# Flat slot orders, an earlier x and spread-out first moves in a cross-attention and expert kernel

**Profiler page.** The page is one execution under the profiler, slowest core; times in us unless marked ns, Lnnn a source line. Parts: engine busy times, 40 slices in busy tenths (PEclk is TensorE's granted clock), DMA queues, the critical chain, the costliest instruction groups (busy, mean ns, idle before and its releaser), DMA issues.

```text
span 794.6 us, 23592 instructions
## 1 busy us (share of the span) xinstructions
PE 757.5 (95%) x10293; PEld 391.2 (49%) x10293; DVE 614.1 (77%) x903; ACT 513.9 (65%) x987; POOL 93.7 (12%) x109
## 2 busy tenths in 40 slices
PE   7789999999999999999999999999999989888996
PEld 5444344444444544444454444444544423777995
DVE  4597998889998898989888988898888800776440
ACT  3463677777777778787677777776678797201321
POOL 4366400000001000000000000001000000202452
PEclk9899999999999999999999999999999999999999
DMA  8445815000001000000010000000000002970121
GB/s 280 118 116 134 200 47 189 20 5 23 3 22 55 22 3 22 2 22 7 18 54 23 2 22 22 2 22 28 30 2 3 2 2 77 380 285 21 34 35 20
DMA packets 33917, 47.17 MB, mean 59 GB/s; under 512 B 4153, under 2 KB 28434, under 8 KB 33402
## 3 DMA queue, kind: packets, MB, share of 16 engines
q1 hardware_dynamic: 30234, 40.51, 16.5%
q0 software_dynamic: 1728, 2.38, 1.8%
q10 hardware_dynamic: 1856, 2.82, 1.1%
HBM read 33.58 MB, written 9.93 MB: 55 GB/s over the span
## 4 chain that ended last, share of the span: by engine, by line
PE 85%; DVE 6%; ACT 3%; issue 2%; DMA 2%; ACTq 1%; POOL 1%; DVEq 0%; POOLq 0%
PE psum L1126 43%; PE psum L1220 22%; PE psum L1367 4%; PE psum L1382 3%; DVE mx L1491 2%; PE psum L1172 2%; ACT p_ring L945 2%; PE psum L1050 2%; PE psum L1145 1%; DMA x_res<-in_x 1%; PE psum L1159 1%; PE psum L1165 1%; PE psum L1067 1%; DVE p_ring L1707 1%; PE psum L1325 1%
## 5 line engine op out<-in xcount | busy, mean ns | idle before, releaser
L945 ACT ACTIVATE p_ring<-psum 128x512 f32<-128x512 f32 x832 | 442.0, 602 | 140.8 <-PE psum L1126 138.5
L1491 DVE TENSOR_REDUCE mx<-psum 128x1 f32<-128x802 f32 (+1 forms) x512 | 486.1, 987 | 52.2 <-PE psum L1126 36.0
L1126 PE MATMUL psum<-q_st,k_st 101*32 101x512 bf16 x3328 | 276.5, 381 | 5.7 <-ACT p_ring L945 5.2
L1126 PE MATMUL psum<-k_st,q_st 99*32 99x401 bf16 (+1 forms) x3824 | 247.7, 335 | 1.5 <-DVE mx L1491 0.8
L1220 PE MATMUL psum<-p_ring,v_sb 128*32 128x512 f32 x1664 | 216.5, 593 | 0.0
L1126 PEld LDWEIGHTS psum<-k_st,q_st 99*32 99x32 bf16 x3824 | 94.1, 96 | 147.8 <-DVE mx L1491 57.3
L1126 PEld LDWEIGHTS psum<-q_st,k_st 101*32 101x32 bf16 x3328 | 88.6, 96 | 144.6 <-ACT p_ring L945 102.8
L1010 ACT ACTIVATE hT<-psum,b_sb 128x128 f32<-128x128 f32 x64 | 17.5, 380 | 81.4 <-PE psum L1367 81.4
L1220 PEld LDWEIGHTS psum<-p_ring,v_sb 128*32 128x32 f32 x1664 | 50.0, 110 | 26.1 <-ACT pv_sb L928 3.2
L759 POOL TENSOR_TENSOR ve<-mv,eps_sb 128x2 f32<-128x2 f32 x6 | 1.2, 194 | 456.9 <-DVE mv L1540 456.9
L1033 PE MATMUL psum<-ident 128*128 128x128 f32 x236 | 33.8, 298 | 2.4 <-POOL ident L657 1.9
(11 more groups left out here) (175 smaller groups left out, 543.3 us busy)
## 6 DMA issues: line engine op xcount, KB each, us to landing
k_st<-in_w SPq DMA_DIRECT2D x6, 1024.0 KB, 11.5
q_st<-qparts SPq DMA_DIRECT2D x84, 64.0 KB, 2.3
wslot<-in_w SPq DMA_DIRECT2D x4, 1024.0 KB, 10.3
k_st<-kparts SPq DMA_DIRECT2D x18, 208.0 KB, 4.5
qparts<-p_ring SPq DMA_DIRECT2D x6, 384.0 KB, 4.1
out_x<-x_res SPq DMA_DIRECT2D x4, 512.0 KB, 3.0
xn_rows<-xn SPq DMA_DIRECT2D x4, 512.0 KB, 3.3
q_st<-in_w SPq DMA_DIRECT2D x2, 1024.0 KB, 14.4
```

Of the source, the lines that this page charges most:

```text
L945: act.activation(p_ring[:, p_place(g, s), hh, :], st[:, ST_PLACE[n], :], ACT.Exp).then_inc(exp_done, 1)
L1126: ins = pe.matmul(place[lo:lo + HSLOT, :], weights[:, lo:lo + HSLOT], moving, start=True, stop=True)
L1491: dve.tensor_reduce(mx[:, t * HG + hh, half:half + 1], w[:, :, 0:HALF[half][1]], AX.XY, ALU.max) \
```

**Timings so far.**

| what | value |
|---|---|
| time before, median of 3 (lowest to highest) | 796.33 us (793.88 to 796.87) |
| the profiled execution's own time, and its span | 796.34 us, 794.6 us |
| TensorE (PE) busy | 757.5 us, 95% of the span |
| VectorE (DVE) busy | 614.1 us, 77% |
| ScalarE (ACT) busy | 513.9 us, 65% |
| GpSimd (POOL) busy | 93.7 us, 12% |
| share of the chain that ended last: PE, DVE, ACT, DMA | 85%, 6%, 3%, 2% |

**Computes.**

```python
# x: 2048 x 256, ctx: 1601 x 256, 16 heads of 16, 8 experts of 1024 with 128 tokens each
q, k, v = split(ln(x) @ Wq.T + bq), split(ctx @ Wk.T + bk), split(ctx @ Wv.T + bv)
scores = (q @ k.T * tau + delta[:, None, None, :]) / sqrt(16)
x = x + merge(softmax(scores) @ v) @ Wo.T + bo
y = ln(x)
G, I = top_k(softmax(y @ Wg.T).T, 128)          # for each expert, its 128 tokens
ex = y[I]
out = gelu(ex @ W1 + b1) @ W2 + b2
x = x + zeros.at[I].add(G[..., None] * out)
```

**Change tried.**

- The order of a slot is one flat string for each kind of slot (s a score unit, m a maxima unit, P a product with V, M, A, t, j, x, r the small ones), no longer bound to key tiles; ScalarE's copies and normalisations stand at numbered units.
- The first block of x is the first DMA of the SP queue, where it was the fourth on ScalarE's; ctx comes in three stretches of columns in place of two; blocks 1 to 3 of x and the late weights are asked for later.
- The twelve moves of the first K parts are split between SP (8) and GpSimd (4), and the high part of Q is moved by SP where ScalarE did it.
- The last bank of job 3 is a piece between maxima, and there are four pieces for each five maxima, where it was three for each four.
- The late tiles of V go to another PSUM place and are made between the first maxima of the second group, of which three (before: two) are made ahead of the first slot.
- 12 warm-up matmuls at the start in place of 17; a memset on GpSimd raises the semaphore after the first gather, where a plain increment did.

The diff, cut to its core (blank lines left out):

```diff
--- before.py
+++ after.py
@@ -56,20 +56,15 @@
 LAG = 2
 P1_USES = HG * TB * len(HALF)
...
-OPEN_EARLY = 2
-OPEN_STEPS = [3, 3, 3, 3, 3, 4, 3, 4, 4]
-assert len(OPEN_STEPS) == len(P1_STEPS) and sum(OPEN_STEPS) == P1_USES - OPEN_EARLY
-assert sum(P1_STEPS) == P1_USES - P1_EARLY and sum(EARLY_STEPS) == P1_EARLY
-assert len(P1_STEPS) + len(EARLY_STEPS) == KT
+OPEN_EARLY = 3
 SLOT_USES = P1_USES + 2
-POST = [(3, ("turn", 0)), (3, ("turn", 1)), (4, ("proj", 0)), (5, ("proj", 1)), (8, ("xnT", 0)), (8, ("xnT", 1)),
...
+POST_USES = 8
+COPY_AT = {"plain": 6, "post": 8, "end": 10, "last": 7}
+NORMALISE_AT = [26, 28, 30, 33]
+ROUTE_AT = 46
 HALVES = 2
 ITER_USES = G * SLOT_USES + POST_USES
...
 STORED_GROUPS = [(1,), (1,), ()] + [(0, 1)] * 6
-WARM_UP, WARM_FETCH = 17, 12
+WARM_UP, WARM_FETCH = 12, 12
 WARM_SEARCH, WARM_ROUND = 5, 5
...
 NEAR_JOBS = 3
+FIRST_BY_SP = (16 * 5, 16 * 3)
...
 PRO_USES = 1 + V_NEAR
 PRO_PARITY = PRO_USES % 2
-USE_V_LAST, USE_ROW, USE_OPEN, USE_V_LATE, USE_OPEN_REST = (P1_USES + i for i in range(5))
-A_USES = PRO_USES + USE_OPEN_REST + OPEN_EARLY - 1
+USE_V_LAST, USE_ROW, USE_OPEN = (P1_USES + i for i in range(3))
+A_USES = PRO_USES + USE_OPEN + OPEN_EARLY
 assert V_USES == V_NEAR + 2
@@ -149,63 +146,54 @@
...
-ORDER_FIRST = ("01P2u3u 0u1uP2u3u 01uPu23u 01uPu23 0u1uPu23u 0u123u 0uPu1uPu23u "
-               "01uPuu23 0uPu12u3 0u12uPu3 01u2uPu3 0uPu1u23u 01uPu23").split()
-ORDER_PLAIN = ("u01u2P3uu 01P23u 0u1Pu23 0u1uPu23u 01uP23u 0uP1u23u 01uPu2u3 "
-               "01uP2u3 0uP1u23 0u1uPu23 0uP1u23 0u1uPu2u3 01uPu23").split()
-ORDER_POST = ("0u1uPu2u3 01uPu23u 01u2u3Pu 0uP1u2u3 0uPuu1u23u 0P1u23u 0u12uP3 "
-              "0u12u3 0uPu1uPu23u 01u23uPuu 0u12uP3uu 0u12u3Pu 01uPu23").split()
-ORDER_END = ("u01u2P3uu 01P23u 0u1Pu23 0u1uPu23u 01uP23u 0uP1u23u 01uPu2u3 "
-             "01uP2u3 0uP1u23 0u1P23 0P123u 01P23 01P23").split()
-ORDER_LAST = ["012P3"] * (LAG + 1) + ["012P3u"] + ["012P3"] * (KT - LAG - 2)
...
+ORDER_FIRST = ("smssmssmsPmssmsPsmssmssmPmssmPmsmPmssmssmPmssmssmPmsmPmssmsmsssmsmssmPmssmssmPmsssmPmssmPmsssMsm"
+              "smPmssms")
+ORDER_PLAIN = ("msssmPsmssmPsmssAssmsmsPmsmsssmPmsssmsmPsmsmsPmssmPmssmssmPmssmsPmsmssPsmsmsssmPsMssmsmsPsmsmsss"
+              "msP")
+ORDER_POST = ("smsssmsmPmsssmPmsmsPmssmPmssAsmssmPmsssttsssmjsmssmsjsmPsmPmssmPmssxsmssmPmsmsPsxrssmsmsPMssmsrs"
+              "smsmsPmssmP")
+ORDER_END = ("smsmsssmsPssmsmsPmssmsPsmsAssmsmsPsmsmssPmsssmsmsPmssmsPmsmssPsmssmsPsmsmssPsssPsMssssPssP")
+ORDER_LAST = ("sssPssssPssssPssssPsAsssPssssPssssPssssPssssPssssPssssPssssPssssPs")
...
+def slot_order(**kind):
+    out, at = [], {c: 0 for c in "sPmMAtjxr"}
+    first_max = OPEN_EARLY if kind["first"] else P1_EARLY
+    for item in slot_tiles(**kind):
+        n = at[item]
+        at[item] += 1
+        if item == "s":
+            out.append(("score", (n // HG, n % HG)))
+        elif item == "P":
+            out.append(("pv", n - LAG))
+        elif item == "m":
+            n += first_max
+            out.append(("p1", n) if n < P1_USES and kind["rest"] else ("early", n - P1_USES))
+        else:
+            out.append(({"M": "mT", "A": "aT", "t": "turn", "j": "proj", "x": "xnT", "r": "route"}[item], n))
+    assert at["s"] == QK_UNIT and at["P"] == KT
+    assert at["m"] == (P1_USES - first_max if kind["rest"] else 0) + (P1_EARLY if kind["early"] else 0)
     return out
@@ -491,11 +483,11 @@
         @block.sync
         def _(sp):
             def load_x(i):
-                assert i
                 sp.dma_start(x_res[:, TB * i:TB * i + TB, :],
                              x[i * QB:(i + 1) * QB, :].rearrange("(t p) d -> p t d", p=P)).then_inc(in_x[i], 16)
+            load_x(0)
             sp.dma_start(tau_sb[:, :], tau.partition_broadcast(P)).then_inc(in_tau, 16)
             sp.dma_start(bk_sb[:, :], bk).then_inc(in_small, 16)
             sp.dma_start(bq_sb[:, :], bq).then_inc(in_small, 16)
...
+            sp.wait_ge(in_ctx_next, 32)
             load_x(1)
             sp.dma_start(bv_bc[:, :], bv.partition_broadcast(P)).then_inc(in_bv, 16)
             load_x(2)
-            load_x(3)
-            sp.dma_start(wo_sb[:, :, :], woT.rearrange("(c p) o -> p c o", p=P)).then_inc(in_late, 16)
-            sp.dma_start(wg_sb[:, :, :], wgT.rearrange("(c p) e -> p c e", p=P)).then_inc(in_late, 16)
-            sp.dma_start(bo_bc[:, :], bo.partition_broadcast(P)).then_inc(in_late, 16)
-            sp.dma_start(b1_sb[:, :, :], b1).then_inc(in_late, 16)
+            def load_late():
+                sp.dma_start(wo_sb[:, :, :], woT.rearrange("(c p) o -> p c o", p=P)).then_inc(in_late, 16)
+                sp.dma_start(wg_sb[:, :, :], wgT.rearrange("(c p) e -> p c e", p=P)).then_inc(in_late, 16)
+                sp.dma_start(bo_bc[:, :], bo.partition_broadcast(P)).then_inc(in_late, 16)
+                sp.dma_start(b1_sb[:, :, :], b1).then_inc(in_late, 16)
             def load_q(b, g):
                 rows = qparts[g, :, :, bass.ds(b * QB, QB)].rearrange("n (d h) q -> n d h q", h=HG)
...
             first_k(0, 0, part_hi)
             first_k(1, 0, part_hi)
             first_k(0, 1, part_mid)
-            first_k(1, 1, part_mid)
-            first_k(0, 2, part_lo)
-            first_k(1, 2, part_lo)
+            near_q(0, 0, part_hi, 3, q_first)
             store_job(0)
             store_job(1)
+            load_x(3)
             for part, made in enumerate((part_hi, part_mid, part_lo)):
                 near_q(1, part, made, 3, q_loaded[1])
             await_job(0)
             await_job(1)
             store_job(3)
             load_k(1)
...
+            def first_k(job, part, made):
+                pool.wait_ge(made, job + 1)
+                lo, n = job_columns(job)
+                for j, (of_k, _) in enumerate(PRODUCTS):
+                    if of_k == part:
+                        pool.dma_start(k_st[product_rows(j), 0:HG, lo:lo + n], parts[job][0:GR, part, 0:n]) \
+                            .then_inc(k_first_pool[job], 16)
             rstd_of(0)
             delta()
-            rstd_of(1)
             pool.wait_ge(d_chain, 5)
             pool.wait_ge(ones_rows, 1)
             pool.dma_start(dparts.rearrange("j (t k) -> t j k", k=P), dl_parts[:, :, :]).then_inc(d_stored, 16)
-            rstd_of(2)
+            rstd_of(1)
             pool.wait_ge(d_stored, 16)
             load_delta(slice(0, HG), k_delta)
-            rstd_of(3)
+            first_k(0, 2, part_lo)
+            first_k(1, 1, part_mid)
+            first_k(1, 2, part_lo)
+            rstd_of(2)
+            rest_of(NEAR_JOBS)
             pool.wait_ge(q_first, 16 * NPROD)
             load_delta(slice(HG, H), k_delta_rest)
-            for j in range(NEAR_JOBS, len(JOBS)):
+            rstd_of(3)
+            lo(NEAR_JOBS)
+            for j in range(NEAR_JOBS + 1, len(JOBS)):
                 rest_of(j)
                 lo(j)
...
                 if e == 0:
-                    pool.sem_inc(first_asked, 1)
+                    pool.memset(behind[:, :], 0.0).then_inc(first_asked, 1)
...
             act.dma_start(wk_sb, wkT.rearrange("(c p) o -> p c o", p=P)).then_inc(in_wk, 16)
-            for c in range(NC):
-                act.dma_start(ctx_sb[:, c, 0:2 * QB], ctxT[c * P:(c + 1) * P, 0:2 * QB]).then_inc(in_ctx, 16)
-            act.dma_start(x_res[:, 0:TB, :], x[0:QB, :].rearrange("(t p) d -> p t d", p=P)).then_inc(in_x[0], 16)
+            for k, landed in enumerate((in_ctx, in_ctx_next)):
+                for c in range(NC):
+                    act.dma_start(ctx_sb[:, c, k * QB:(k + 1) * QB], ctxT[c * P:(c + 1) * P, k * QB:(k + 1) * QB]) \
+                        .then_inc(landed, 16)
...
-                        act.wait_ge(k_first[before], 16 * NPROD)
+                        act.wait_ge(k_first[before], FIRST_BY_SP[before])
+                        act.wait_ge(k_first_pool[before], 16 * NPROD - FIRST_BY_SP[before])
                     elif before == 2:
@@ -909,17 +921,15 @@
             act.wait_ge(in_small, 32)
             act.wait_ge(tau_ready, 1)
             act.activation(bq_tau[:, :], bq_sb[:, :], ACT.Copy, scale=tau_q[:, 0:1]).then_inc(tau_ready, 1)
-            for what, i in ((full, 0), (hi, 0), (full, 1), (hi, 1), (turned_near, 0), (mid, 0), (mid, 1),
-                            (full, 2), (hi, 2), (mid, 2), (normalise, 1), (full, 3), (hi, 3), (turned_x, 1),
+            for what, i in ((full, 0), (hi, 0), (turned_near, 0), (full, 1), (hi, 1), (mid, 0),
+                            (full, 2), (hi, 2), (mid, 1), (mid, 2), (normalise, 1), (full, 3), (hi, 3), (turned_x, 1),
                             (normalise, 2), (mid, 3), (full, 4), (hi, 4), (normalise, 3), (mid, 4),
                             (full, 5), (hi, 5), (full, 6), (hi, 6), (mid, 5), (turned_x, 2), (turned_x, 3),
                             (mid, 6), (full, 7), (hi, 7), (mid, 7), (full, 8), (hi, 8), (mid, 8)):
                 if (what, i) == (full, 2):
                     act.wait_ge(tau_ready, 2)
```

(114 more changed lines are left out.)

**After the run.** The edit saved 2.4% of the run time.

The changed kernel took 777.06 us (median of 4 runs, 775.50 to 777.76) beside 796.12 us before (793.88 to 796.87): a ratio of 0.9764, 95% interval 0.9747 to 0.9781. The forecast was 789.5 us, with a range down to 784. Four later runs of the same program gave a median of 780.24 us (776.02 to 782.02), a ratio of 0.9792 (0.9755 to 0.9829); the spread of 6 us within one program is part of what follows.

A forecast was written before the change was run, and what follows sets the result against it. The prediction took TensorE's matmuls to bound the slots, and DMA and small engines the start. It summed 5 us (start), 1 (slot orders), 0.5 and 0.5 to 7 us of gain: 789.5 us, range 784 to 795.5.

The forecast's parts named there:

- A new order leaves the same columns to stream: In the 16 slots: TensorE is the bound, so reordering gains at most 0.2 us a slot, 0 to 3 us, 1 likely.
- The seam to the first slot and the last slots: TensorE idles 3.1 of 25 us before the first slot, 4.9 of 40 in the last: 0.5 us gain each.
- The start gives 5 us: Before the slots: earlier x, spread Q moves and a shorter TensorE wait overlap, taken as 5 us together.
- x 3 to 4 us earlier: At the start: the first x, landing at 11.33 us, should land 3 to 4 us earlier when asked for first.
- Q's moves spread: At the start: three of six moves of Q leave ScalarE's queue, about 0.66 us each to issue, gaining 1 to 2 us.
- most of a 4.15 us wait gone: After Q lands at 30.99 us: most of TensorE's 4.15 us wait for K parts or delta rows goes.
- An earlier start moves the stretch behind bodily: Between start and slots: TensorE and VectorE are busy 19.60 and 19.08 of 20 us, so nothing more is saved.
- The memset is worth under 0.5 us: After the first gather, on GpSimd: replacing the plain increment by a memset gains under 0.5 us.
- The rival, 800 us by GpSimd's K moves and stalls of VectorE's two places: GpSimd's K moves come last, VectorE's maxima places stall 0.5 us in each of 16 slots: 800 us; chance of slower 0.07.

**Why the prediction was wrong.**

The kernel went from 796.12 to 777.06 us. The main cause is the new order of units inside the slots: with the old orders put back into the changed kernel, and with them the old places of ScalarE's copies, it took 786.63 us, and its 16 slots took 590.4 us where the changed kernel's take 580.9. The forecast was 789.5 us, 7 us of gain where 19 came. (Its sum of 7 us, taken off the 796.33 us from which it started, gives 789.3.) In bold stands what the prediction said, in short, and behind it what came.

- **A new order leaves the same columns to stream; at most 0.2 us a slot, 1 us in all.** This is the step that failed. It took a chain of matmuls with 0.1% of issue for a TensorE at its limit. The slots gave 9.7 us: 0.4 to 0.8 us for a plain one, 0.9 for a post one. A matmul of 512 columns is drawn 380 ns long where the next starts 213 ns after it, so a wait of 0.1 us leaves no gap in the view. A score or maxima unit that finds its PSUM place taken starts 52 to 56 ns after the end of ScalarE's or VectorE's instruction, at every late start of slots 2 to 14 that does not follow a small matmul. In four slots the late starts add up to 5.96 us before (3.20 ahead of score units, 1.08 ahead of maxima units, 1.68 ahead of small matmuls) and to 3.46 after (2.15, 0 and 1.31): 2.50 us, for the 2.48 by which the four slots became shorter. With a shorter exponential (491 for 597 ns) the score units' delays nearly vanished from plain slots, and the difference of four slots between the orders fell from 2.53 to 1.53 us. The rest is put to VectorE's places and to the small matmuls of the post slot by the late starts found in the trace, and no run took them away by themselves. The page before held a hint: the weight loads of score units stood idle for 144.6 us, 102.8 of them ended by ScalarE. It is a hint at the place and not a price, as with the shorter exponential in the old order 90.5 us of such idle time stayed, most of it behind matmuls in flight. The Trainium skill, Perfetto Trace Analysis, section Tensor Engine Instruction (MATMUL, LD_WEIGHTS), says that the profiler estimates a matmul's end and does not observe it; the trace agrees, with 380 ns drawn and 213 ns from start to start. The Trainium skill, TensorE: Matmul & The Clock Gate, section "Step-by-step: what each phase is for", says that TensorE pulls weight loads ahead of matmuls in flight; the trace agrees where nothing is waited for, with loads that begin 171 or 217 ns ahead of their matmul, against 2 ns at a unit that waited for ScalarE.
- **The seam to the first slot and the last slots: 0.5 us each.** About the right size: the first slot became 0.5 us shorter, and the last two together about 1 us. They are part of the 9.7 us above, so the forecast had some 2 us in all for what gave 9.7.
- **The start gives 5 us: x 3 to 4 us earlier, Q's moves spread, most of a 4.15 us wait gone.** The mechanism was right, the size too small in the first profile: 7.9 us to the first exponential. VectorE first read x 5.6 us earlier, Q lay in place 1.9 us earlier, and the wait was 0.14 us. That wait was for the delta rows, whose load was issued at 31.27 us before and took 3.7 us to land. With their load alone put back behind x's third block in the changed kernel, the first maxima began at 35.45 us again (29.25 changed, 35.14 before) and the kernel took 784.73 us.
- **The clock had no term in the sum.** Before, the granted clock was 0.77 from 30 to 45 us, behind TensorE's wait, and 0.83 from 70 to 80; in the first profile after it was 1.00 in both. The same changed program, profiled again, met 0.67 from 30 to 45 us and reached its first exponential 5.6 us later (76.9 against 71.3 us); seven profiles of the changed start lie between 71.3 and 77.0. So the start is worth 2 to 8 us, by the execution. Why it differs stays open; the five warm-up matmuls that the change leaves out were not put back by any run.
- **An earlier start moves the stretch behind bodily and saves nothing more.** Nearly so: from the first maxima to the first exponential it was 44.1 us before, 42.1 after at a full clock, and 46.2 in the second profile after at the lower one.
- **The memset is worth under 0.5 us.** It was worth 2.4 us or more. From the last exponential to the end of the span, the seven profiles with the memset have 121.5 to 122.4 us, and the three without it 124.8 to 125.2; eight runs with the memset have a median of 777.7 us, eight without 780.9. Without it, VectorE's marking (2.29 us, two inputs in SBUF) starts 0.1 us ahead of GpSimd's gather, and the gather ends 1.00 us after the marking does: 3.18 us long in place of 1.13. Behind the long gather the granted clock also fell, to 0.91 or 0.92 over some 20 us in each of the three profiles without the memset; in the seven with it the clock was 1.00 there (no run parts this from the rest of the cost). The Trainium skill, SBUF — State Buffer, section Who interferes with whom, says that a VectorE instruction with two inputs in SBUF contends with a GpSimd instruction that reads SBUF, and that the order of issue decides which one blocks. This trace agrees for the gather that came second. It does not for a marking that came 0.02 us behind a gather: that one kept its 2.30 us.
- **The rival, 800 us by GpSimd's K moves and stalls of VectorE's two places**, did not come: GpSimd's moves of K end no wait in the chain, and the late starts of maxima units went from 7 in four slots to none.

The terms as measured by the two traces are 7.9 + 9.7 + 2.4 = 20.0 us of span, for 19.1 us between the medians.

**What to carry to other kernels.**

Read a TensorE that looks full by the starts of its matmuls, not by its gaps: compare start to start with the columns streamed, and use the idle time ahead of the weight loads to find who was waited for. Here 1.0 us of a plain slot's 35.4 lay in late starts, and an order of units that asks less often for a PSUM place just before its reader is done won over a third of it. A small wait that ends a start-up stage can cost more than its length, since the granted clock can fall behind it, and not in every execution: so time such a change in many runs, and read the clock of each before a difference of 1% is given to an edit. Before a small synchronising instruction is called free, see what it lets start beside its neighbour.

**What the runs showed of the hardware.**

- One program, many starts: two profiles of the changed kernel reached the first exponential at 71.3 and 76.9 us, with the granted clock at 1.00 and 0.67 from 30 to 45 us, and single runs of it lay between 775.5 and 782.0 us, in step with mean clocks of 0.999 to 0.985. The Trainium skill, TensorE: Matmul & The Clock Gate, section "What's actually happening", says that the count of slow matmuls at a kernel's start varies with the phase of a free-running gate; eight runs of one program here show such a spread, if not its cause.
- A matmul that waited for ScalarE or VectorE to leave its PSUM place started 52 to 56 ns after the end of that instruction, before the change, after it and with a shorter exponential alike; its weight load of 96 ns did not come on top.
- A gather on GpSimd was stretched from 1.13 to 3.18 us by a VectorE instruction of 2.29 us that began 0.1 us earlier; where the same VectorE instruction began 0.02 us after a gather, neither was longer.
- An exponential shorter by 0.1 us moved a part of the wait instead of removing it: in plain slots score units were hardly delayed any more, and maxima units were.
